# A recommender's forward pass: one product and one set of row weights reordered on VectorE, cleared-tile matmuls before the last four groups

## The edit

`brand_block(2)` stands right after the one-hot tiles on VectorE, before the weights of the features, and no longer in the loop's first round. `weights_of_rows` stands in the loop's round 1, after `h1b(1)` and `brand_block(3)`. The factorization terms of groups 0 and 1 are done in round 2 and not in round 1. TensorE does two products of a cleared 128x512 tile ahead of the transposes of each of the groups 5 to 8; nothing reads their result.

```diff
-MACHINE_AFTER = {1: (0, 1), 3: (2, 3), 5: (4, 5), 6: (6,), 7: (7,), 8: (8,)}
+MACHINE_AFTER = {2: (0, 1), 3: (2, 3), 5: (4, 5), 6: (6,), 7: (7,), 8: (8,)}
...
+FILL_FROM = 5
+FILL_ROWS = 2
...
             one_hot(14)
+            brand_block(2)
             _, compared = weights_of_features()
             price_terms()
-            m = weights_of_rows(compared)
-            dve.wait_ge(dve_done, m)
-            for g in range(GROUPS):
+            for g in range(1, GROUPS):
                 if g >= SHARED:
                     h1b(g)
                 if g + 2 < GROUPS:
                     brand_block(g + 2)
+                if g == 1:
+                    m = weights_of_rows(compared)
+                    dve.wait_ge(dve_done, m)
...
             for g in range(GROUPS):
                 ahead = g + 2
+                if g >= FILL_FROM:
+                    hot_tiles(TILES)
+                    keep_busy(psId, FILL_ROWS)
                 transposes(g)
```

## The program it belongs to

```python
# 2048 tokens, nine id features and a price; E = 16
feat = one-hot of the nine ids (later ids win on the same column), price/1000 in the last column
logit_dense = feat @ w_dense + b_dense
logit_fm = 0.5 * sum(square(feat @ fm_v) - square(feat) @ square(fm_v), axis=1)
deep_in = concat([table[i][id] for the nine features] + [price])    # 77 columns
h = relu(deep_in @ W1 + b1)     # 256
h = relu(h @ W2 + b2)           # 128
h = relu(h @ W3 + b3)           # 64
y = logit_dense + logit_fm + (h @ Wo + bo)[:, 0]
```

## The kernel as it stood

| | us |
|---|---|
| median of three runs (lowest, highest) | 60.19 (59.82, 60.8) |
| the profiled execution, its own time | 59.76 |
| its span | 57.8 |
| TensorE busy, VectorE busy, ScalarE busy, GpSimd busy | 46.6, 34.0, 24.0, 31.9 |
| start of `layer1` of groups 0 to 8, by the chain of waits | 14.86, 22.93, 29.84, 33.95, 38.07, 42.18, 46.09, 49.46, 52.07 |
| last addition of the kernel, by the chain of waits | 55.54 |

### Its profile

One profiled execution on the slowest core, in us unless ns is written; L12 is line 12 of the kernel. 1 busy time (PEld: TensorE's weight loads), 2 busy tenths in 40 slices (PEclk: granted clock), 3 DMA queues, 4 the chain that ended last, 5 costly groups with the idle time before them and its releaser, 6 DMA issues.

```text
span 57.8 us, 1199 instructions
## 1 busy us (share of the span) xinstructions
PE 46.6 (81%) x420; PEld 34.3 (59%) x422; DVE 34.0 (59%) x121; ACT 24.0 (41%) x70; POOL 31.9 (55%) x39
## 2 busy tenths in 40 slices
PE   1999999989999601999899699699699796969420
PEld 0343477877784501898479489499486674748120
DVE  1129989999379993039905007956019959576610
ACT  0554168839725105200623642650842634535310
POOL 4077777777777767777776777776774000000000
PEclk9999999999999996555599999999999999999995
DMA  0698222222223122323222222232113100000000
GB/s 0 100 301 281 12 12 13 11 24 15 15 15 12 13 11 18 15 13 15 12 24 12 13 12 16 12 21 13 13 22 16 8 0 0 0 0 0 0 6 6
DMA packets 2183, 1.60 MB, mean 28 GB/s; under 512 B 1025, under 2 KB 1921, under 8 KB 2177
## 3 DMA queue, kind: packets, MB, share of 16 engines
q0 software_dynamic: 1024, 0.54, 17.5%
q1 hardware_dynamic: 720, 0.49, 3.3%
q10 hardware_dynamic: 432, 0.49, 2.7%
HBM read 1.51 MB, written 0.01 MB: 26 GB/s over the span
## 4 chain that ended last, share of the span: by engine, by line
PE 72%; DVE 11%; ACT 8%; issue 4%
PE psH L745 16%; PE psX L782 13%; PE psF L714 9%; PE psH L755 8%; PE psH L768 6%; ACT h L363 6%; PE psH L757 6%; PE psF L719 4%; PE psH L695 4%; PE psH L776 3%; PE psId L695 2%; DVE hot L548 1%; DVE dup L530 1%; DVE terms L435 1%; DVE same L522 1%
## 5 line engine op out<-in xcount | busy, mean ns | idle before, releaser
L314 POOL DMA_INDIRECT Z<-user_rec,ridx x16 | 15.7, 980 | 6.4 <-issue 4.3
L314 POOL DMA_INDIRECT Z<-item_rec,ridx x16 | 15.5, 970 | 4.9 <-issue 4.9
L745 PE MATMUL psH<-XT,w_sb 101*128 101x256 f32 (+1 forms) x36 | 10.1, 408 | 2.8 <-ACT XT L354 2.8
L572 DVE TENSOR_SCALAR h<-psH,facts_sb 128x256 f32<-128x256 f32 (+1 forms) x8 | 3.6, 450 | 12.9 <-PE psH L745 12.9
L363 ACT ACTIVATE h<-psH,facts_sb 128x256 f32<-128x256 f32 (+1 forms) x9 | 4.1, 450 | 12.0 <-PE psH L757 12.0
L745 PEld LDWEIGHTS psH<-XT,w_sb 101*128 101x128 f32 x36 | 6.3, 205 | 3.7 <-issue 3.2
L782 PE MATMUL psX<-still 128*128 128x512 bf16 x23 | 7.2, 480 | 1.3 <-DVE still L421 1.2
L714 PE MATMUL psF<-part,hot 125*128 125x100 bf16 x96 | 7.4, 213 | 0.0
L768 PE MATMUL psH<-h,w_sb 128*64 128x128 f32 x32 | 4.1, 307 | 3.9 <-ACT h L363 3.9
L358 ACT ACTIVATE h<-psH,facts_sb 128x256 f32<-128x256 f32 (+1 forms) x10 | 4.5, 453 | 5.1 <-PE psH L745 5.0
L755 PE MATMUL psH<-h,w_sb 128*128 128x256 f32 (+1 forms) x18 | 6.2, 427 | 0.4
(11 more groups left out here) (85 smaller groups left out, 66.4 us busy)
## 6 DMA issues: line engine op xcount, KB each, us to landing
w_sb<-weights ACTq DMA_DIRECT2D x1, 288.0 KB, 4.2
emap<-spread SPq DMA_DIRECT2D x1, 256.0 KB, 3.9
Z<-user_rec,ridx POOLq DMA_INDIRECT x16, 3.2
Z<-item_rec,ridx POOLq DMA_INDIRECT x16, 2.9
tab<-tables ACTq DMA_DIRECT2D x1, 153.0 KB, 3.1
slot_sb<-slots SPq DMA_DIRECT2D x1, 128.5 KB, 2.9
ids<-ints SPq DMA_DIRECT2D x1, 72.0 KB, 3.9
facts_sb<-facts ACTq DMA_DIRECT2D x1, 35.0 KB, 2.1
```

The source lines that it names most:

```text
L314: pool.indirect_dma_start(out=Z[:, t, at:at + REC], out_offset=None, in_=table, in_offset=bass.IndirectOffsetOnAxis(ap=ridx[:, f, t:t + 1] ...
L745: nc.tensor.matmul(psH1[c][:, 0:SIZES[g] * P], w1s[:, c * P:(c + 1) * P], XT[:, tokens(g)], start=True, stop=True).then_inc(h1_done, 1)
```

## Measured

The edit saved 7.3% of the run time.

The changed kernel takes 55.61 us (median of all four runs, the lowest 55.5) beside 60.03 us of the kernel before on the same chip; the ratio is 0.9268, with a 95% interval of 0.9211 to 0.9325.

What follows compares the result with a forecast made beforehand. TensorE was taken to bound the kernel from group to group, with GpSimd's gathers limiting the gain at group 6. The sum was 60.19 - 3.7 + 0.3, or 56.8 us, between 56.2 and 57.9 with 8 chances in 10.

Steps and rivals of the forecast that it cites:

- The main cause: TensorE ahead of layer 1 of group 1: with `brand_block(2)` ahead, the 2.8 us standstill goes and that layer starts near 20.2.
- The half clock: TensorE behind the standstill, granted clock 0.50: the slow clock goes with the standstill, another 2.8 us.
- The gathers as the new bound: Group 6: last gather lands at 41.1, layer 1 not before 42.4; 3.7 of 5.6 us kept, groups 5 and 6 wait.
- The cleared products: Groups 5 to 8, about 0.45 us each: hidden in waiting for 5 and 6, delay layer 3 0.15 us each for 7, 8.
- the forecast's rival: Waits for rows near 36 and 40 us bring the half clock back: 5.6 us, ending about 62; slower by over 2%, 0.02.
- The base: Whole kernel: 60.19 us as the time from which 3.7 was taken and to which 0.3 was added.
- The row weights: VectorE: the moved weights fit behind `brand_block(3)`, off the path.

## Afterwards

### Why the prediction was right in its mechanism and wrong in its size

**The main cause.** The product of the third pair, moved ahead of the weights on VectorE, let layer 1 of the second pair start at 20.27 us instead of 22.93, without TensorE standing still 2.8 us ahead of it, and so at the full clock: the third pair followed after 4.23 us instead of 6.75. With that product moved alone the kernel took 55.62 to 56.19 us, a ratio of 0.929, where the whole change has 0.927; one execution, in which the clock fell near the end, took 57.55. This step was forecast as it came: layer 1 of the second pair near 20.2.

**The half clock: right.** The forecast gave 2.8 us, half of the 5.6 us of the trace that it let the two effects save, to the clock of 0.50 behind the standstill; the trace shows 2.5. With the standstill left in place and filled with products of a cleared tile (and two more such products ahead of each of the last four groups) the clock stayed at 1.00, the step from the second pair to the third fell from 6.75 to 4.22 us, and the time was 57.83 us beside 59.98. The Trainium skill, "TensorE: Matmul & The Clock Gate", Part 1, says that the clock is gated down by default and that activity of the array releases it; the trace agrees, with 1.00 under twelve products that compute nothing that is read, and 0.50 without them.

**The gathers as the new bound: right, but mis-sized.** The forecast let TensorE's lead of 5.6 us run into the gathers of group 6, and kept 3.7. The lead was 5.12 us at group 5 and 4.14 at group 6. That 5.6 was some 0.4 too much did no harm, because the sum went by the gathers. Groups 5 and 6 were both to wait for rows; only group 6 did, for 0.84 us. That the gathers took the rest is shown: with two of group 6's gathers left out the kernel took 54.74 us instead of 55.61. The step that failed is "GpSimd issues gathers at an unchanged pace. The last one of group 6 starts at 38.02 and lands some 3.1 us later, at 41.1". It started at 37.48 and landed 2.88 us later, at 40.37: 0.73 us sooner. The trace of the kernel before was the latest of six: its first five gathers took 1.05 to 1.10 us each, where most take 0.94, and in the five other kernels with all 32 gathers the last one of group 6 started at 37.40, 37.23, 37.23, 37.91 and, in the changed kernel, 37.48. And 3.1 us is the median of all gathers, while that of the item rows is 2.9 in the page's list of transfers, and the last gather of a group is one of item rows. The other way, the path from landing to layer 1 was set at 1.3 us and took 41.95 - 40.37 = 1.58, which by luck took back 0.28 of it. Together: layer 1 of group 6 came at 41.95 instead of 42.4, or 0.45 us sooner.

**The cleared products: mis-sized.** They were given 0.15 us for each of the two single-tile groups, 0.3 together. They cost 0.03 there: the steps from group 6 to 7 and from 7 to 8 took 3.37 and 2.64 us, before 3.37 and 2.61, and without the products 3.37 and 2.61. From layer 1 of group 6 to the last addition it is 0.08 at most, 9.53 us beside 9.45. Two products take 0.43 us and the transposes of one tile 0.11, and both fit into the 0.65 us that layer 3 waits for ScalarE's relu anyway. That they kept the clock up near the wait for rows isn't shown: without them it stayed at 1.00 through a standstill of 0.62 us in the one execution that has a trace. Nor did the waits for rows bring the half clock back in the trace of the changed kernel, as the forecast's rival had it: the clock was 1.00 through the 0.84 us. Of its execution of 59.85 us no trace tells.

**The base: mis-chosen.** The gain was taken from the median, 60.19 us, while the trace it was read from belongs to an execution of 59.76. That is 0.43 us. The landing at 41.1 is a point of that trace too, so what was added up from it belongs to the 59.76. TensorE's start differs between executions, with layer 1 of group 0 between 14.70 and 15.57 us over seven traces, earliest in that of the kernel before, while GpSimd's first gather starts at 3.31 there and at 3.29 in the changed kernel; that this is what lies between 59.76 and 60.19 isn't shown. The three terms, with the products at 0.3 - 0.08 = 0.22, make 0.45 + 0.22 + 0.43 = 1.10 of the 1.19 us between the forecast of 56.8 and the measured 55.61. The range, which began at 56.2, had no room for all of them in one direction.

**The row weights: right.** They were said to fit behind the product of the fourth pair, off the path. They do; in their old place, with the product moved, layer 2 of the second pair waited 0.4 us for VectorE's relu, and layer 1 of the third pair came 0.7 us later. No wait for rows was left there, so this delay took its place; with 55.62, 56.17 and 56.19 us beside 55.61 it stays open how much of it is hidden.

### What to carry to other kernels

When a standstill of TensorE is removed, add to it what the granted clock shows behind it: here the half clock cost nearly as much again, and dead products in the wait bring that half back alone. Then look for the stream that runs on regardless of TensorE, here GpSimd's gathers, and ask at which group the lead meets it; size that point by the duration of the very transfer that comes last there and by more than one trace of the stream. Dead products that fit into a wait for another engine cost next to nothing (here 0.03 to 0.08 us in all), so work out the wait for the group in question.

### What the runs showed that was not expected

The pace of GpSimd's gathers differs between executions: the start of the last gather of group 6 ranged from 37.23 to 38.02 us over the traces with all 32 gathers, with most gathers at 0.94 us and single ones at 1.05 to 1.15. Which of them are slow, and why, stays open. The Trainium skill, "DMA: Bandwidth & Descriptors", SWDGE vs HWDGE vs iDMA, says that software on GpSimd builds the descriptors of the transfers it issues; the 0.94 us that GpSimd is busy for each gather here, with 0.30 us between two, fit that.

The clock can also fall where TensorE had not been standing still for long. In the kernel with the brand product moved alone it fell near 47.8 us (windows of that execution: length; busy PE, PEld, DVE, ACT, POOL; granted clock, DMA share, GB/s):

```profile
46.00:47.00 1.00, 0.87 (x8) 0.81 (x8) 0.40 (x2) 0.37 (x1) 0.00 (x0) 1.00 0.00 0
47.00:48.00 1.00, 0.56 (x4) 0.38 (x4) 0.90 (x5) 0.52 (x2) 0.00 (x0) 0.88 0.00 0
48.00:49.00 1.00, 1.00 (x5) 0.67 (x5) 0.42 (x4) 0.36 (x1) 0.00 (x0) 0.50 0.00 0
```

TensorE had been busy 0.56 of the microsecond in which it fell and 0.87 of the one ahead, and the kernel before kept 1.00 through much the same stretch (0.48 of the microsecond from 48 on, with 0.89 ahead of it). Why it fell in one and not in the other was not settled.
